# A two-layer attention kernel: where the first layer's query, keys, values and score products are made

**Profile.** The page is one execution under the profiler, slowest core; times in us unless marked ns, Lnnn a source line. Parts: engine busy times, 40 slices in busy tenths (PEclk is TensorE's granted clock), DMA queues, the critical chain, the costliest instruction groups (busy, mean ns, idle before and its releaser), DMA issues.

```text
span 933.1 us, 19115 instructions
## 1 busy us (share of the span) xinstructions
PE 807.6 (87%) x7137; PEld 516.2 (55%) x7137; DVE 757.6 (81%) x1078; ACT 258.5 (28%) x469; POOL 380.2 (41%) x394
## 2 busy tenths in 40 slices
PE   5679889889899988988998886999999469999986
PEld 1355565466455556646545563777777345555553
DVE  5789988999988999989999865588884277888883
ACT  1111212112112121211212111444444234544452
POOL 2323522542541553354154244366652244444421
PEclk9799999999989999999999997999999779999999
DMA  7012102101102110100000043555454332333310
GB/s 238 3 67 69 50 19 67 56 11 67 67 0 67 67 41 26 67 31 2 34 22 0 13 149 96 158 161 166 158 162 139 118 104 80 103 90 100 92 45 34
DMA packets 32077, 71.01 MB, mean 76 GB/s; under 512 B 6128, under 2 KB 6256, under 8 KB 31792
## 3 DMA queue, kind: packets, MB, share of 16 engines
q1 hardware_dynamic: 25424, 49.88, 15.3%
q0 software_dynamic: 6320, 20.71, 8.0%
q10 hardware_dynamic: 304, 0.01, 0.0%
HBM read 49.88 MB, written 20.71 MB: 76 GB/s over the span
## 4 chain that ended last, share of the span: by engine, by line
PE 44%; DVE 29%; POOL 12%; issue 8%; ACT 5%; DVEq 1%; DMA 1%; POOLq 0%; another core or an unknown queue 0%; ACTq 0%
PE ps L1159 38%; POOL w_exp L421 7%; PE ps L1163 5%; DVE w_exp L795 4%; DVE stats L726 3%; POOL rstd L414 2%; DVE X L1063 2%; DVE ps L773 2%; DVE work L771 2%; ACT ps L591 2%; POOL veps L411 2%; DVE w_exp L765 2%; DVE X L805 1%; ACT work L579 1%; DVE work L865 1%
## 5 line engine op out<-in xcount | busy, mean ns | idle before, releaser
L1159 PE MATMUL ps<-w_exp,work 128*32 128x256 f32 (+1 forms) x1494 | 202.9, 403 | 8.5 <-DVE w_exp L765 8.0
L421 POOL TENSOR_TENSOR w_exp<-w_exp 128x512 f32<-128x512 f32 x96 | 119.8, 1271 | 156.2 <-DVE w_exp L795 155.1
L795 DVE TENSOR_TENSOR w_exp<-ps,work 128x1024 f32<-128x1024 f32 x128 | 150.6, 1218 | 17.0 <-PE ps L1159 13.4
L765 DVE TENSOR_TENSOR w_exp<-work 128x1024 f32<-128x1024 f32 (+1 forms) x96 | 148.2, 1586 | 5.2 <-ACT work L558 5.2
L1159 PEld LDWEIGHTS ps<-w_exp,work 128*32 128x32 f32 (+1 forms) x1494 | 112.6, 135 | 59.5 <-DVE w_exp L765 33.8
L1159 PE MATMUL ps<-work 32*128 32x256 f32 (+1 forms) x1152 | 96.4, 410 | 40.9 <-DVE w_exp L795 36.4
L411 POOL TENSOR_SCALAR veps<-mv 128x1 f32<-128x1 f32 x64 | 26.0, 407 | 242.0 <-DVE mv L731 241.9
L1159 PE MATMUL ps<-w_exp,w_att 64*64 64x256 f32 (+1 forms) x1312 | 106.1, 404 | 20.7 <-ACT w_exp L698 11.5
L1159 PEld LDWEIGHTS ps<-work,w_shared 128*128 128x128 f32 x1024 | 116.7, 192 | 12.4 <-issue 12.4
L1159 PE MATMUL ps<-work,w_shared 128*128 128x128 f32 x1024 | 122.8, 278 | 0.0
L1159 PEld LDWEIGHTS ps<-work 32*128 32x128 f32 (+1 forms) x1152 | 66.3, 198 | 88.8 <-issue 55.7
(11 more groups left out here) (148 smaller groups left out, 1032.0 us busy)
## 6 DMA issues: line engine op xcount, KB each, us to landing
y_slots<-work SPq DMA_DIRECT2D x47, 256.0 KB, 2.4
ctx_t<-in_ctx SPq DMA_DIRECT2D x32, 256.0 KB, 2.6
w_exp<-in_w_gu SPq DMA_DIRECT2D x16, 512.0 KB, 3.7
X<-in_x SPq DMA_DIRECT2D x16, 256.0 KB, 4.0
w_exp<-in_w_dn SPq DMA_DIRECT2D x16, 256.0 KB, 4.3
x_rows<-work SPq DMA_DIRECT2D x16, 256.0 KB, 2.0
out<-w_exp SPq DMA_DIRECT2D x16, 256.0 KB, 2.0
w_shared<-in_w_sgu SPq DMA_DIRECT2D x1, 2048.0 KB, 9.4
```

What stands on the lines that cost most here:

```text
L421: pool.tensor_tensor(z[:, 0:SLOT // 4], z[:, 0:SLOT // 4], z[:, SLOT // 4:SLOT // 2], ALU.add).then_inc(s.pairs_added, 1)
L765: dve.tensor_tensor(zr[slot][:, at * T:(at + nw) * T].rearrange("p (w t) -> p w t", w=nw), q.unsqueeze(1).broadcast_to([P, nw, T]), window ...
L795: dve.tensor_tensor(half_slot(n).rearrange("p (w c t) -> p c w t", w=GW, c=4), ps[:, bank:bank + 2, :].rearrange("p b (h w t) -> p (b h) w ...
L1159: return pe.matmul(out, lhsT, rhs, start=start, stop=stop, **kw)
```

**Timings so far.**

| what | value |
|---|---|
| time, median of three runs (lowest, highest) | 939.24 us (936.9, 941.38) |
| the profiled execution: its own time; its span | 934.92 us; 933.1 us |
| busy in the span: PE, DVE, ACT, POOL | 807.6, 757.6, 258.5, 380.2 us |
| busy between 200 and 232 us: PE, DVE, ACT, POOL | 28.66, 29.51, 6.07, 13.95 us |
| granted TensorE clock in that stretch | 1.00 |
| first output product (L795) of two turns in a row starts at | 200.03 us, 232.80 us |
| the product that needs the last up block (L865) starts at | 231.28 us |
| one pair sum on POOL (L421), mean | 1.271 us |

**Computes.**

```python
x = x + tanh(g_xattn[0]) * attention0(layernorm(x), ctx)
x = x + tanh(g_ffn[0]) * moe(layernorm(x))
...
def attention0(x, cond):
    q, k, v = Wq @ x + bq, Wk @ cond + bk, Wv @ cond + bv      # per batch, 64 x 512
    k, v = pad(k, 8, 7), pad(v, 8, 7)
    dots[h, t, w] = sum_d q[h, d, t] * k[h, d, t + w] * hd ** -0.5
    attn = softmax(dots, axis=w)
    out[h, d, t] = sum_w attn[h, t, w] * v[h, d, t + w]
    return Wo @ out + bo
```

**Change tried.** The query stays in PSUM bank 1, where VectorE's score products read it and add its bias (`scalar_tensor_tensor`); ScalarE's copy of it in SBUF remains for GpSimd, which makes the four products of the third score block (`multiply_windows`). VectorE's `qk` has five instructions in place of six. The keys and values of the next tile are projected together behind the first spreading round, each as two 64x64 matmuls, into banks 6 and 7, with the halves of v swapped; ScalarE copies v to a buffer of its own (`keep_v`) and later, by `copy_v`, to the padded tile. The next query is projected ahead of the sixth output step. The first three output steps follow the third spreading round. The third score block stands before the transposes and the router, and gate and up run in one piece. GpSimd's order changes too. The declarations of three semaphores are left out of the diff.

```diff
--- before.py
+++ after.py
@@ -49,8 +49,11 @@
 CT = 64
 CHUNKS = T // CT
 STEPS, ROUNDS = 8, 4
-QK_STEPS = ((0, 0, 2, 0), (0, 2, 2, 2), (1, 0, 2, 4), (1, 2, 2, 6), (2, 0, 4, 8), (0, 0, 4, 12))
-QK_OF_GROUP = 2, 4, 5, 6
+QK_STEPS = ((0, 0, 2, 0), (0, 2, 2, 2), (1, 0, 2, 4), (1, 2, 2, 6), (0, 0, 4, 12))
+QK_OF_GROUP = 2, 4, 0, 5
+SLOT_OF_GROUP = 0, 1, 2, 0
+POOL_GROUP, POOL_SLOT = 2, 2
+QBANK = 1
 SBANK, RBANK, PB_BANKS = 4, 6, 6
 AV_SLOTS = (1, 0), (1, 1), (2, 0), (2, 1), (0, 0), (0, 1), (1, 0), (1, 1)
 GW = 4
@@ -146,6 +149,7 @@
         topi = w1(8).bitcast(U32)
         topf = w1(2)
         zr = [w1l(SLOT) for _ in range(3)]
+        v_next = work[:, used[1]:used[1] + T]
 
 
         w2 = lambda n: carve(work, 2, n)
...
@@ -437,16 +441,29 @@
                 pool.tensor_tensor(counts[:, bass.ds(i + 1, 1), :], counts[:, bass.ds(i + 1, 1), :],
                                    onehot[:, bass.ds(i, 1), 1, :], ALU.add).then_inc(s.counted, 1)
 
+            def multiply_windows(i):
+
+                z = zr[POOL_SLOT]
+                pool.wait_ge(s.q_copied, i + 1)
+                pool.wait_ge(s.k_copied, i + 1)
+                if later(i):
+                    pool.wait_ge(s.w_done, STEPS * i - 4)
+                for n in range(GW):
+                    at = POOL_GROUP * GW + n
+                    pool.tensor_tensor(z[:, n * T:(n + 1) * T], q, k_pad[:, at:at + T], ALU.mult).then_inc(s.pool_qk_done, 1)
+
             def turn(i, before2=True, before=True, after=True):
+                multiply_windows(i)
                 if before:
                     root()
+                if before2:
+                    pool.wait_ge(s.b_normed, i)
+                    add_ffn(i - 2)
                 if after:
                     root()
-                add_pairs()
-                if before2:
-                    add_ffn(i - 2)
                 if before:
                     count(i - 1)
+                add_pairs()
 
             root()
             turn(0, before2=False, before=False)
@@ -555,7 +572,7 @@
 
             def copy_q(i):
                 sc.wait_ge(s.q_projected, i + 1)
-                sc.activation(q, ps[:, RBANK, :], ACT.Identity, bias=bias_att[:, 0:1]).then_inc(s.q_copied, 1)
+                sc.activation(q, ps[:, QBANK, :], ACT.Identity, bias=bias_att[:, 0:1]).then_inc(s.q_copied, 1)
 
             def copy_k(i):
                 sc.wait_ge(s.k_projected, i + 1)
@@ -563,11 +580,21 @@
                     sc.wait_ge(s.d_done, 4 * i)
                 sc.activation(k_pad[:, LEFT:LEFT + T], ps[:, RBANK + 1, :], ACT.Identity, bias=bias_att[:, 1:2]).then_inc(s.k_copied, 1)
 
+            def keep_v(i):
+
+                sc.wait_ge(s.v_projected, i + 1)
+                if later(i):
+                    sc.wait_ge(s.v_copied, i)
+                for h in range(2):
+                    rows, other = slice(h * C, (h + 1) * C), slice((1 - h) * C, (2 - h) * C)
+                    sc.activation(v_next[other], ps[rows, RBANK, :], ACT.Identity,
+                                  bias=bias_att[rows, 2:3]).then_inc(s.v_kept, 1)
+
             def copy_v(i):
-                sc.wait_ge(s.v_projected, i + 1)
+                sc.wait_ge(s.v_kept, 2 * (i + 1))
                 if later(i):
                     sc.wait_ge(s.w_done, STEPS * i)
-                sc.activation(v_pad[:, LEFT:LEFT + T], ps[:, 3, :], ACT.Identity, bias=bias_att[:, 2:3]).then_inc(s.v_copied, 1)
+                sc.activation(v_pad[:, LEFT:LEFT + T], v_next, ACT.Copy).then_inc(s.v_copied, 1)
 
             def gate_swapped(i):
 
@@ -609,10 +636,15 @@
                     gate(i - 1)
                 if after:
                     copy_k(i + 1)
+                    keep_v(i + 1)
+                    sc.wait_ge(s.k_copied, i + 2)
+                    sc.wait_ge(s.v_kept, 2 * (i + 2))
+                    sc.sem_inc(s.r_free, 1)
                     copy_q(i + 1)
 
             sc.wait_ge(s.iota_done, 4)
             copy_k(0)
+            keep_v(0)
             copy_q(0)
             sc.wait_ge(s.heads_turned, 2)
             for f in range(2):
@@ -760,11 +792,11 @@
                     dve.wait_ge(s.w_done, STEPS * i - 2)
                 if n == 2 and later(i):
                     dve.wait_ge(s.w_done, STEPS * i)
-                if n == 5:
+                if n == 4:
                     dve.wait_ge(s.d_done, 4 * i + 1)
-                dve.tensor_tensor(zr[slot][:, at * T:(at + nw) * T].rearrange("p (w t) -> p w t", w=nw),
-                                  q.unsqueeze(1).broadcast_to([P, nw, T]), windows(k_pad, w, nw, 1, T),
-                                  ALU.mult).then_inc(s.qk_done, 1)
+                dve.scalar_tensor_tensor(zr[slot][:, at * T:(at + nw) * T].rearrange("p (w t) -> p w t", w=nw),
+                                         ps[:, QBANK, :].unsqueeze(1).broadcast_to([P, nw, T]), bias_att[:, 0:1],
+                                         windows(k_pad, w, nw, 1, T), ALU.add, ALU.mult).then_inc(s.qk_done, 1)
 
             def scores_max(i):
                 dve.wait_ge(s.d_done, 4 * (i + 1))
@@ -1164,26 +1196,37 @@
                 ins.then_inc(done, 1)
 
             def project_q(i):
+
                 pe.wait_ge(s.a_normed, i + 1)
+                if later(i):
+                    pe.wait_ge(s.av_read, STEPS - 2)
+                mm(ps[:, QBANK, :], w_att[:, 0, :], xn[:, :]).then_inc(s.q_projected, 1)
+
+            def kv_may_start(i):
+
+                pe.wait_ge(s.ctx_loaded, 16 * (i + 1))
                 if later(i, 2):
                     pe.wait_ge(s.r_read, i - 1)
-                mm(ps[:, RBANK, :], w_att[:, 0, :], xn[:, :]).then_inc(s.q_projected, 1)
-
-            def project_k(i):
-                pe.wait_ge(s.ctx_loaded, 16 * (i + 1))
-                if later(i, 2):
                     pe.wait_ge(s.xo2_ready, 2 * (i - 1))
-                mm(ps[:, RBANK + 1, :], w_att[:, 1, :], ctx_t[:, :]).then_inc(s.k_projected, 1)
-
-            def project_v(i):
-                mm(ps[:, 3, :], w_att[:, 2, :], ctx_t[:, :]).then_inc(s.v_projected, 1)
+
+            def project_kv(i):
+
+                lo, hi = slice(0, C), slice(C, P)
+                mm(ps[hi, RBANK, :], w_att[lo, 2, lo], ctx_t[lo, :])
+                mm(ps[lo, RBANK + 1, :], w_att[lo, 1, lo], ctx_t[lo, :])
+                mm(ps[hi, RBANK + 1, :], w_att[hi, 1, hi], ctx_t[hi, :]).then_inc(s.k_projected, 1)
+                mm(ps[lo, RBANK, :], w_att[hi, 2, hi], ctx_t[hi, :]).then_inc(s.v_projected, 1)
 
             def scores(i, g):
 
-                pe.wait_ge(s.qk_done, QK_OF_GROUP[g])
+                if g == POOL_GROUP:
+                    pe.wait_ge(s.pool_qk_done, GW)
+                    pe.sem_clear(s.pool_qk_done)
+                else:
+                    pe.wait_ge(s.qk_done, QK_OF_GROUP[g])
                 if g == 3:
                     pe.sem_clear(s.qk_done)
-                slot = zr[g % 3].rearrange("p (w t) -> p w t", w=GW)
+                slot = zr[SLOT_OF_GROUP[g]].rearrange("p (w t) -> p w t", w=GW)
                 for f in range(2):
                     for c in range(4):
                         at = (2 * c + f) * CT
@@ -1227,12 +1270,16 @@
                 pe.sem_clear(s.p_ready)
                 spread_round(0)
                 if after:
-                    pe.wait_ge(s.q_copied, i + 2)
-                    pe.wait_ge(s.k_copied, i + 2)
+                    project_kv(i + 1)
                 for m in range(1, ROUNDS):
                     pe.wait_ge(s.av_read, 2 * m - 1)
                     spread_round(m)
-                    for n in ((0,), (1, 2), (3, 4, 5, 6, 7))[m - 1]:
+                    for n in ((), (0, 1, 2), (3, 4, 5, 6, 7))[m - 1]:
+                        if n == 0 and after:
+                            pe.wait_ge(s.r_free, 1)
+                            pe.sem_clear(s.r_free)
+                        if n == PAIRED - 1 and after:
+                            project_q(i + 1)
                         out_step(n)
 
             def turn_x2(i):
@@ -1265,34 +1312,30 @@
             pe.wait_ge(s.small_loaded, 16 * N_FIRST)
             pe.wait_ge(s.ident_done, 2)
             def turn(i, before2=True, before=True, after=True):
-                project_v(i)
                 scores(i, 0)
                 if before2:
                     for f in range(4):
                         down(i - 2, f)
                 scores(i, 1)
+                scores(i, 2)
                 if before:
                     turn_x2(i - 1)
-                if after:
-                    project_k(i + 1)
-                if before:
-                    pe.wait_ge(s.v_copied, i + 1)
                     route(i - 1)
-                scores(i, 2)
-                if before:
-                    gate_up(i - 1, 0, 0)
                 scores(i, 3)
                 if before:
-                    for f in range(1, 4):
+                    for f in range(4):
                         gate_up(i - 1, 0, f)
-                    for f in range(4):
```

(21 more changed lines are left out.)

**Predicted.** VectorE and TensorE hold each other up in turns, with TensorE's order then setting the end. 0.95 - 0.8 plus about 0.1 gives 0.25 us a turn, 4 us over 15 turns: 935 us, range 921 to 946.

**Effect.** The kernel needs nearly the same time, 0.35% less.

| | before | changed |
|---|---|---|
| time, median (lowest, highest) | 938.95 us (933.66, 944.41) | 936.11 us (933.72, 938.33) |
| ratio to before (95% interval) | | 0.9965 (0.995, 0.9979) |
| the profiled execution: span | 933.1 us | 934.4 us |
| busy in the span: PE, DVE, ACT, POOL | 807.6, 757.6, 258.5, 380.2 us | 793.5, 727.6, 282.4, 419.5 us |
| a turn without a fall of the clock | 32.77 us | 32.17 us |

The change takes 2.8 us off, 0.35%. The profiled execution of before was one of its quickest (934.92 us), so the two spans do not show this gain; the stretches inside them do. Two executions of the kernel before, taken beside the last two experiments, needed 1622.34 and 2742.37 us; they count as slow, and no ratio uses them.

The account below looks back on a forecast made before the run.

Parts of the forecast that it names:

- TensorE's order sets the end of a turn: First layer: VectorE's saving is not all gain; with TensorE's blocks in series, VectorE saves 1.4 us, not 3.
- VectorE loses one 2.25 us product, the others keep their price with q in PSUM: VectorE's score products: one of two 2,048-wide products goes, 2.25 of 4.49 us; three-operand forms reading PSUM cost as before.
- The wait behind GpSimd's root goes: GpSimd's two root instructions, 1.00 and 1.30 us under two-SBUF-tile products, 0.22 and 0.57 outside them; the wait should go.
- From the second score block to gate and up 5.4 us, then 7.45 for eight blocks: the product behind them starts 0.95 us earlier: TensorE's series of score blocks, transposes, copy and routing, then gate and up: the product needing their end starts about 0.95 us earlier.
- The query projection ahead of the sixth output step costs 0.8: Output stretch: the first score product waits for the projection and its copy, near 210.65 against 209.85, 0.8 us lost.
- the delay of 0.2 us for output steps four and five: Output stretch: these steps start some 0.2 us later than 207.44, because a third step went ahead of the last spreading.
- its three parts, 1.09, 1.02 and 0.69: Output stretch, up to the first score product: 1.09 us for output steps four and five, 1.02 projection, 0.69 copy.
- Keys and values fit into an idle stretch: TensorE: the projection of keys and values fits into an idle stretch behind the first spreading; no size given.
- About 0.1 less around the residual: Waits around the residual: a gain of about 0.1 us a turn.

Follow-up runs that it names:

- the last two experiments: Two edits of the changed kernel: only TensorE's longer idle stretch filled by one half spreading round, 924.67 us; next query projected two output steps sooner, 931.98 us.

**Why the prediction was right in its size, and where its terms were off.**

The forecast was 935 us, 0.25 us less in each of 15 turns; measured were 936.11 us after 938.95, a ratio of 0.9965 (0.995 to 0.9979). The size is right by luck: an undersized gain and an unforeseen loss cancel in it.

**The main cause of the small outcome, part one: TensorE's order sets the end of a turn, so most of VectorE's saved work turns into waits.** The forecast said so, and the runs show it. VectorE's score products take 7.26 us in a turn where they took 9.33, but its wait for the last score block went from 0.30 to 1.71 us. With another 1.6 us a turn cut from VectorE's last product, the kernel took 934.71 us, no difference that can be told, and this wait grew to 3.3 us. With only the order of TensorE's blocks changed, the transposes ahead of the third score block, an undisturbed turn (one without a fall of the clock) went from 32.17 to 31.55 us and the time to 928.06 us.

**Part two, which the forecast did not have: falls of TensorE's clock take back part of what is left.** An undisturbed turn fell from 32.77 to 32.17 us, worth 9.0 us over 15 turns, yet the whole gained 2.8. In the profiled execution the granted clock fell to its lower level in five of 13 inner turns, each time at the end of TensorE's idle stretches of 0.76 and 1.35 us ahead of the second and third spreading rounds, or just behind them; these falls cost 7.9 us together, where three falls cost 5.3 before. It is not only this one execution: over the whole span the mean granted clock was 0.952 to 0.958 in all 20 executions of the changed kernel, with a median of 0.956. In the 34 executions of the kernel before that stand beside the experiments it was 0.947 to 0.969, with a median between 0.962 and 0.963, and there the time went with it: 936.4 to 937.1 us at 0.962 and 0.963, 938.9 to 939.9 at 0.956. From these figures, some 2.5 us is an estimate of what the lower clock costs the changed kernel; it counts both layers. With the longer stretch filled by a half spreading round that nothing needs, there was no fall in the inner turns, all of them took 32.17 us, and the kernel took 924.67 us, 0.9852 (0.98 to 0.9905) of before. More TensorE work made it quicker. The step that failed is the silent one, that the clock would stay as it was.

What makes the clock fall in one turn and not in the next is not shown. The idle stretches alone do not decide it: with the next query projected two output steps sooner, the same 0.76 and 1.35 us stand in every turn, and no inner turn had a fall; the kernel before idled for 1.51 and 0.56 us at the same place, and three turns had one.

Term by term:

- *VectorE loses one 2.25 us product, the others keep their price with q in PSUM.* It lost 2.07 in all; the three-operand products took 2.48, 2.44 and 2.34 us where the two-operand ones had taken 2.51, 2.33 and 2.29 (half of 4.49, with overlap). Right.
- *The wait behind GpSimd's root goes.* Right: the two root instructions took 0.22 and 0.57 us instead of 1.00 and 1.30, and the wait of 0.75 us is gone. With the query read from SBUF again it is back, GpSimd's four products take 7.07 in place of 5.06 us, and the kernel takes 961.88 us. The page "SBUF — State Buffer" of the Trainium skill, section "Who interferes with whom", says that a VectorE instruction with two SBUF inputs contends with a GpSimd instruction that reads SBUF, and one with at most one such input does not, outside its two-port modes; these runs agree (7.07 against 5.06 us).
- *From the second score block to gate and up 5.4 us, then 7.45 for eight blocks: the product behind them starts 0.95 us earlier.* It was 5.2 and 7.41, and 1.23 earlier. The mechanism is right, the gain was undersized by 0.28. The 0.95 does not follow from its own two lengths: 5.4 + 7.45 is 1.10 less than the 13.95 us that this stretch had taken. Only 0.13 of the miss is in these lengths.
- *The query projection ahead of the sixth output step costs 0.8.* It cost 0.57: VectorE's first score product waits 0.53 us for the copy. Mis-sized by 0.23, and the part at fault is the delay of 0.2 us for output steps four and five, which did not come: they started 7.37 us behind VectorE's first output product (239.82 - 232.45), 7.41 before. From them to the first score product it took 3.02 us, where the forecast had 3.01 by its result (its three parts, 1.09, 1.02 and 0.69, add up to 2.80). That the wait for the copy could simply be removed was not borne out: with the projection two output steps sooner it fell to 0.24, but a later VectorE sum ran 1.12 us in place of 0.69 beside GpSimd's products, and the turn took 32.45.
- *Keys and values fit into an idle stretch.* Right: 1.09 us of four 64x64 products, behind which TensorE is still idle for 0.76.
- *About 0.1 less around the residual.* Nothing came of it: 7.52 us against 7.48.

The terms give 0.60 us a turn where 0.25 had been forecast. Of the 9.0 us, the profiled pair shows 5.1 between the first and the sixteenth maximum of the scores, of which each turn has one: falls of the clock in the inner turns take 2.5 us more than before, and the first turn, 36.14 us for 35.28, takes about 1.5. Behind the sixteenth maximum the changed profile loses 5.9 us more (416.7 against 410.8), 4.2 of them before VectorE reads the tokens counted for each expert, with the granted clock at 0.57 in a stretch of 10 us there where it had been 1.00. Whether those falls follow from the change, or from where in time the last turn ends, was not isolated. The profiled run of before was also 4 us below its median, so these later losses belong to this pair and are not a share of the measured 2.8 us. How the changed kernel's loss divides among the other executions is not shown. Nor was it measured what GpSimd's products or the new place of the keys and values bring alone.

**What to carry to other kernels.**

When work leaves the busiest engine, add up the other engine's series of blocks from release to release before counting the gain: here 2.07 us of VectorE work became 0.60, and a swap of two blocks on TensorE was worth as much again. Look also at the idle stretches that an order leaves on TensorE, and at the granted clock behind them: filling 1.12 of 1.35 us of idle time with matmuls that nothing needs gave more than the whole change. Work that goes to GpSimd beside VectorE wants VectorE's operands out of SBUF; one of them in PSUM was worth some 26 us (961.88 against 936.11).

**What the runs showed of the hardware that was not expected.**

Two idle stretches of 0.76 and 1.35 us, with 1.15 us of matmuls between them, stood in every inner turn of the changed kernel, and the granted clock fell behind them in five of 13. With 0.23 in place of 1.35 it fell in no inner turn, but neither did it with both stretches as they were and the query projected sooner. And the interference of VectorE and GpSimd costs both: with two SBUF operands on each side, two VectorE products took 3.43 us for 2.48 while GpSimd's four took 7.07 for 5.06. Which of the two pays went with which had started first: VectorE's sum of two SBUF tiles started 0.09 us ahead of GpSimd's fourth product in the changed kernel, and the two took 0.69 and 1.73 us; with the query projected sooner it started 0.70 us behind that product, and they took 1.12 and 1.27.
